# Eight bf16 products of constants at four places of TensorE's queue, and gates, copies and products of two state space layers moved to other engines

## The chip, the cores and the metric

The kernel runs on one Trainium2 chip, as one program on 8 cores that do not talk to each other. Each core has TensorE (PE in the profile, with PEld for its weight loads), VectorE (DVE), ScalarE (ACT), GpSimd (POOL) and the queue of SyncE (SP), which starts the transfers. The metric is the device time of the slowest of the 8 cores, in microseconds; less is better.

## The reference, cut to what matters

The input is 64 sequences of 125 frames with 128 features, padded to 128 frames and put together by 8: 16 tokens of 1024 features each, 1024 tokens in all. One row stands for one stage:

```python
x = relu(x @ w1.T + b1) @ w2.T + b2                       # 1024 -> 512 -> 256
for i in range(2):                                        # encoder layers, 8 heads
    x = x + attention(_ln(x)) @ wo[i].T + bo[i]
    x = x + relu(_ln(x) @ ffw1[i].T + ffb1[i]) @ ffw2[i].T + ffb2[i]
h = x
h = h + latent_attention(_layernorm(h))                   # 16 heads, causal
h = h + qlinear(gelu(qlinear(_layernorm(h), w1, b1)), w2, b2)   # 256 -> 1024 -> 256
    # qlinear: x and w rounded to 127 steps of max(abs(.)), one maximum over the whole tensor
z = _layernorm(h)
for i in range(2):                                        # state space layers, of z
    xs, res = split(rmsnorm(z) @ Wi.T + bi)               # 256 -> 512 + 512
    u = silu(depthwise_conv1d(xs, 5 taps))
    dlt, B, C = split(u @ Wx.T)                           # 64 + 16 + 16
    delta = softplus(dlt @ Wdt.T + bdt)
    s_t = exp(delta_t * A) * s_(t-1) + (delta_t * u_t) * B_t    # 16 states of 512 channels
    y_t = sum over states (s_t * C_t) + u_t * D
    z = z + (y * silu(res)) @ Wo.T + bo
h = h + rmsnorm(z)
h = h + mixture_of_depths(_layernorm(h))                  # the best 8 of 16 tokens of a sequence get an MLP of 1024
```

## The kernel before, in words

The order of the work is written out by hand, engine by engine, in two blocks. Each engine has its own function in each block, and counted semaphores (`wait_ge`, `then_inc`) tie them together. At the end of a block every engine drains and meets the others, and only then does the next block begin (L310 to L318).

*The shared block.* The rounding in `qlinear` needs a maximum over all tokens, so every core computes all 1024 tokens of the first stages, in two groups A and B of 512. A core's own 8 sequences, 128 tokens, come first in its group A. In the MLP the f32 operands are split into a high and a low part: ACT writes the high ones (L1102 for a weight tile, L1107 for a token tile), DVE the low ones (L782), and `mlp_hidden` on PE (L433) makes three products of the parts per output tile (`PART_PAIRS`: high by high, high by low, low by high), four output tiles per step. For the first step, weight and token tile have one semaphore, and PE waits for both low parts. The last stage is the rounded MLP: DVE quantises the tokens (`quantise`, L940 and L942, one call for each group), then the second weight (`quantise_weight(1)`), PE expands to 1024 features (L659), ACT takes the gelus (L1212, 16 tiles of 128x512), DVE follows with the maxima of what is there (six reductions, L1056, of four, four, four, two, one and one tile), and then the scale, the quantising of the core's own 128 tokens, the product L737 and a layer norm follow one after another. POOL clears the conv's padded buffer (L1354) when the token scale is known.

*The own block.* It has the core's own 128 tokens: two state space layers, then the mixture of depths. Features lie on the partitions, four tiles of 128 channels. In a layer, the squares of ACT (L1650) begin the norm; PE turns the tokens (L1422) and makes xs (L1427). The conv of two of the four tiles is made by PE (L1435), that of the other two by DVE taps (L1520, L1523); ACT's Silu gives u (L1664). PE makes the gates' products (L1415, `gates`), then x_proj from u (L1442), and, after DVE's copy (L1580), dt (L1449); ACT makes the softplus of two halves (L1675 to L1679), DVE delta (L1532) and du = delta times u (L1536). PE spreads B and C over the partitions (L1380), in four parts of four states; DVE copies B to SBUF (L1541).

The scan goes in 8 chunks, each of 2 states by 4 channel tiles by 128 tokens: POOL makes a chunk's input, du times B (`chunk_input`, L1497); ACT makes its decays, the exponentials, in PSUM (L1693); DVE scans it (L1553) and weighs it with C (L1560), for the chunks 4 to 6 POOL does that (L1732, `POOL_WEIGHS`), from copies of C that ACT makes (L1699); PE sums the states (L1402, `reduce_states`). Then DVE multiplies with the gate (y, L1595), PE makes the out product (L1467) and DVE adds (L1599). ACT takes the gates' Silus (L1668) directly after u's, in the table set that Silu needs, and loads the other set then (L1670).

In the mixture of depths L1474 turns the tokens again, L1479 is its first product, in two halves of 16 instructions. A product of f32 operands stands in the trace as two instructions; in the rows of an engine's order below it counts once.

## Time and profile before

| | us |
|---|---|
| median of 3 runs (lowest, highest) | 393.25 (393.06, 406.67) |
| the profiled execution's own time | 392.64 |
| its span, on core 1, the slowest | 390.7 |
| spans of the eight cores | 387.0 to 390.7 |
| PE busy | 301.0 (77%) |
| DVE busy | 256.7 (66%) |
| ACT busy | 184.3 (47%) |
| POOL busy | 72.1 (18%) |

The profile shows one execution on the slowest core, all times counted from the start of its span. The busy shares are means over stages with different limits; the trace of a stage tells which engine others wait for there. In a row of the timeline the first two numbers are start and duration, and a bracket at the end holds the engine's idle time just before and what ended it. PEclk is the TensorE clock that was granted, as a share of 2.4 GHz.

### The profile page before, as it was taken

The numbers are of one execution on the slowest core, as the hardware profiler recorded it, in microseconds if no ns is written. First come the engines' busy times: TensorE is split into PE (matmuls) and PEld (weight loads), VectorE is DVE, ScalarE is ACT, GpSimd is POOL, SyncE is SP. The second block draws the span as 40 slices with busy tenths as digits, with TensorE's granted clock in tenths as the row PEclk, the third lists the DMA queues.
The fourth block names the chain that finished last, engine by engine and source line by source line (L and its number), as shares of the span: only waits on it lengthen the run. The fifth ranks groups of instructions, "written<-read, shape, count | busy, mean of one in ns | idle before, by whom it ended". The sixth has DMA issues, their size and how long they took to land. (4 is left out here: it accounts for less than half of the span.)

```text
span 390.7 us, 7383 instructions; the slowest of 8 cores (387.0 to 390.7 us)
## 1 busy us (share of the span) xinstructions
PE 301.0 (77%) x3124; PEld 236.7 (61%) x3124; DVE 256.7 (66%) x435; ACT 184.3 (47%) x386; POOL 72.1 (18%) x44
## 2 busy tenths in 40 slices
PE   0999999999589998499996555752986668876755
PEld 0888896977465787375465444211975458755554
DVE  1525766869747857849348989873469854698541
ACT  2422648356534657424552213672286813849122
POOL 0000000022000102000007000100049920498300
PEclk9999999999979999989999555595699998969978
DMA  7999920300045300000000000110000000000000
GB/s 160 265 278 283 270 96 2 109 2 2 2 167 174 123 10 3 2 0 0 3 2 5 3 4 0 39 68 2 0 2 0 1 0 2 2 2 0 0 0 13
DMA packets 9104, 20.46 MB, mean 52 GB/s; under 512 B 2220, under 2 KB 3886, under 8 KB 8176
## 3 DMA queue, kind: packets, MB, share of 16 engines
q1 hardware_dynamic: 9072, 20.00, 17.5%
q8 instruction: 24, 0.39, 0.4%
q14 instruction: 8, 0.07, 0.1%
HBM read 19.87 MB, written 0.13 MB: 51 GB/s over the span
## 5 line engine op out<-in xcount | busy, mean ns | idle before, releaser
L433 PE MATMUL banks<-rounded_group 128*128 128x512 f32 x192 | 45.9, 402 | 9.5 <-DVE rounded_group L782 9.5
L433 PEld LDWEIGHTS banks<-rounded_group 128*128 128x128 f32 x192 | 37.3, 195 | 17.4 <-DVE rounded_group L782 9.5
L1402 PE MATMUL banks<-group,kept 128*128 128x256 f32 x128 | 33.8, 413 | 18.1 <-DVE group L1560 10.1
L1497 POOL TENSOR_TENSOR group<-encoder,group 128x1024 f32<-128x1024 f32 x16 | 37.1, 2353 | 28.5 <-DVE encoder L1536 28.5
L1402 PEld LDWEIGHTS banks<-group,kept 128*128 128x128 f32 x128 | 24.6, 201 | 25.6 <-DVE group L1560 12.7
L1693 ACT ACTIVATE banks<-encoder,kept 128x120 f32<-128x120 f32 x128 | 37.3, 347 | 5.2 <-DVE group L1553 5.2
L1553 DVE TENSOR_TENSOR_SCAN group<-banks,group 128x1024 f32<-128x1024 f32 x16 | 36.5, 2285 | 4.2 <-ACT banks L1693 3.1
L782 DVE TENSOR_TENSOR rounded_group<-first,rounded_group 128x512 fp32r<-128x512 f32 x24 | 15.4, 688 | 25.3 <-ACT rounded_group L1102 20.8
L483 PE MATMUL banks<-kept,group 128*128 128x128 f32 x96 | 18.7, 322 | 7.7 <-DVE group L771 7.7
L495 PE MATMUL banks<-rounded_group,rounded_first 128*128 128x512 f32 x64 | 21.4, 405 | 1.6 <-ACT rounded_group L1130 1.6
L771 DVE TENSOR_SCALAR group<-kept 128x256 f32<-128x256 f32 x48 | 16.6, 408 | 8.6 <-ACT kept L1081 8.6
L483 PEld LDWEIGHTS banks<-kept,group 128*128 128x128 f32 x96 | 13.2, 158 | 13.4 <-DVE group L771 12.2
L1316 POOL TENSOR_TENSOR kept<-kept,encoder 128x1024 f32<-128x1024 f32 x4 | 8.6, 2138 | 62.8 <-PE banks L495 56.0
L757 DVE BATCH_NORM_STATS2 kept<-kept 128x6 f32<-128x256 f32 x48 | 18.1, 418 | 0.8
L445 PE MATMUL banks<-encoder,group 128*128 128x256 f32 x64 | 17.2, 429 | 1.8 <-ACT group L1176 1.8
L445 PEld LDWEIGHTS banks<-encoder,group 128*128 128x128 f32 x64 | 13.9, 223 | 4.5 <-issue 2.3
L1165 ACT ACTIVATE group<-group 128x1024 f32<-128x1024 f32 x8 | 8.5, 1059 | 16.0 <-DVE group L826 16.0
L1380 PEld LDWEIGHTS banks<-encoder,kept 128*128 128x128 f32 x128 | 15.7, 196 | 0.3
L1102 ACT ACTIVATE rounded_group<-first 128x512 fp32r<-128x512 f32 x8 | 5.0, 631 | 22.8 <-PE banks L433 15.6
L884 DVE TENSOR_TENSOR kept<-kept,banks 128x512 f32<-128x512 f32 x16 | 10.9, 679 | 7.4 <-PE banks L445 7.4
L1380 PE MATMUL banks<-encoder,kept 128*128 128x128 f32 x128 | 15.7, 280 | 0.0
L495 PEld LDWEIGHTS banks<-rounded_group,rounded_first 128*128 128x128 f32 x64 | 12.0, 188 | 6.1 <-issue 2.2
(205 smaller groups left out, 635.4 us busy)
## 6 DMA issues: line engine op xcount, KB each, us to landing
first<-tok_x SPq DMA_DIRECT2D x16, 256.0 KB, 8.9
first<-tok_w SPq DMA_DIRECT2D x8, 256.0 KB, 7.6
weights<-ffn_w SPq DMA_DIRECT2D x2, 1024.0 KB, 14.0
weights<-mod_w SPq DMA_DIRECT2D x2, 1024.0 KB
first<-mam_in SPq DMA_DIRECT2D x2, 1024.0 KB
encoder<-enc_wqkv SPq DMA_DIRECT2D x2, 768.0 KB
weights<-mla SPq DMA_DIRECT2D x1, 1024.0 KB, 10.1
first<-mam_out SPq DMA_DIRECT2D x2, 512.0 KB
```

The source lines that it names most:

```text
L433: ins = pe.matmul(ps[:, 4 * g + t, :], m.w1_split[:, k % W1_SLOTS, w, t * P:(t + 1) * P], m.x_split[g][:, k % X_SLOTS, x, :], start=(k == ...
L445: ins = pe.matmul(ps[:, 4 * g + bank + t // 2, (t % 2) * D:(t % 2 + 1) * D], src(k)[:, t * P:(t + 1) * P], w(k), start=(k == 0), stop=(k = ...
L483: ins = pe.transpose(ps[:, bank + f, t * P:(t + 1) * P], m.z[g][:, t, f * P:(f + 1) * P], m.ident)
L495: return pe.matmul(ps[:, banks[i], :], wqkv(l, w)[:, k, i * P:(i + 1) * P], m.hT_parts[g][x][:, k, :], **ends)
L757: own.step(v.bn_stats(m.stats[:, g, t, :], tiles_of(m, g)[:, t, :]))
L771: v.tensor_scalar(m.z[g][:, t, :], tiles_of(m, g)[:, t, :], m.mv[:, g, t, 0:1], m.rstd[:, g, t:t + 1], ALU.subtract, ALU.mult).then_inc(s[ ...
L782: v.tensor_tensor(parts[:, 1, :], whole, parts[:, 0, :].bitcast(F32), ALU.subtract).then_inc(s["low_part"], 1)
L1380: ins = pe.matmul(ps[:, bank, j * P:(j + 1) * P], m.ident[:, row:row + 1].broadcast_to((P, P)), m.xd_all, start=True, stop=True)
L1402: ins = pe.matmul(bank, m.ident, m.work[:, n, j].rearrange("p m t -> p (m t)"), start=False, stop=(part == PARTS - 1 and j == CH - 1))
L1497: return eng.tensor_tensor(m.work[:, n], spread(m.du[:, HALF * half:HALF * (half + 1), :], 1, CH), spread(m.b_rows[:, part], 2, HALF), ALU ...
L1553: v.tensor_tensor_scan(w, flat(ps[:, first:last, :]), w, 0.0, ALU.mult, ALU.add).then_inc(s["scanned"], 1)
L1693: ins = act.activation(steps_of(decay[:, j, i, :])[:, :, 1:T], steps_of(m.delta[:, k, :])[:, :, 1:T], ACT.Exp, scale=m.decay_rate[:, l, k, ...
```

## The change

*Products of constants.* `keep_warm` issues eight bf16 products of 128x128 by 128x512, the identity times a spread constant, whose result nobody reads. They stand at four places of PE's queue: behind the last product of the shared block, at the start of the own block, and behind the out product of each of the two layers. The operands are there long before, and no semaphore is waited for.

*MLP start.* The first token tile has its own semaphore, so that ACT splits the first weight tile when that alone is there. For the first step PE makes the four products of high by high parts when the high parts are done, and the eight others when the low ones are.

*Rounded MLP.* DVE quantises the second weight between two steps of the latent attention, which also releases its buffer to the next weight's transfer on SP. The padded buffer is cleared when group B is quantised. The maxima come in nine reductions: pairs, and two single tiles at the end.

*State space layers.* The gates' products go to PE's queue ahead of the reduction of chunk 4, into one bank, and wait for a C copy; ACT's Silus of them go behind the last decays, between two table loads. POOL makes du, half by half, between the chunk inputs; of the first chunk's input POOL makes one half and DVE the other. DVE makes delta ahead of the first B copy, and ACT makes the B copies of parts 2 and 3, behind the first chunk's decays. `skip` on PE waits for those.

```diff
+MAXIMA = ((A, 2, 2), (A, 4, 2), (A, 6, 2), (A, 8, 2), (B, 2, 2), (B, 4, 2), (B, 6, 2), (B, 7, 1), (B, 8, 1))
...
-                sp.dma_start(m.x[:, A, k, :], dram["tok_x"][:, A, k, :]).then_inc(w1_in[k], 16)
+                sp.dma_start(m.x[:, A, k, :], dram["tok_x"][:, A, k, :]).then_inc(w1_in[k] if k else s["x_first"], 16)
...
+        def mlp_hidden_first():
+
+            pe.wait_ge(s["high_part"], 2)
+            for w, x in PART_PAIRS:
+                if w + x:
+                    pe.wait_ge(s["low_part"], 2)
+                for t in range(MLP_HT):
+                    ins = pe.matmul(ps[:, 4 * A + t, :], m.w1_split[:, 0, w, t * P:(t + 1) * P],
+                                    m.x_split[A][:, 0, x, :], start=(w + x == 0), stop=False)
+            ins.then_inc(s["slice_used"][A], 1)
...
-        mlp_hidden(steps[:-1])
+        mlp_hidden_first()
+        mlp_hidden(steps[1:-1])
...
         ins.then_inc(s["ffn_sum"], 1)
+        keep_warm(pe, m, 1, 8)
+
+def keep_warm(pe, m, bank, n):
+
+    for _ in range(n):
+        pe.matmul(m.ps[:, bank, :], m.ident16, spread(m.same_seq, 1, 16), start=True, stop=True)
...
         odd_keys(A)
+        quantise_weight(1)
         latent_keys(B)
...
             v.wait_ge(s["hT"][g], DT * (FFN_NORM + 1))
             quantise(flat(m.hT[g]), 2, flat(m.xq[g]), s["x_q"][g])
-        quantise_weight(1)
-        for n, (g, upto, tiles) in enumerate(((A, 4, 4), (A, 8, 4), (B, 4, 4), (B, 6, 2), (B, 7, 1), (B, 8, 1))):
+        for n, (g, upto, tiles) in enumerate(MAXIMA):
             v.wait_ge(s["a"][g], upto)
             own.step(v.tensor_reduce(m.a_parts[:, n:n + 1], flat(m.hidden[g][:, upto - tiles:upto, :]), AX, ALU.max,
...
-                    act.wait_ge(w1_in[k], 32)
+                    act.wait_ge(w1_in[k], 32 if k else 16)
                     if k >= W1_SLOTS:
                         act.wait_ge(s["slice_used"][B], k - W1_SLOTS + 1)
                     act.activation(m.w1_split[:, k % W1_SLOTS, 0, :], m.w1[:, k, :], ACT.Copy).then_inc(s["high_part"], 1)
+                    if k == 0:
+                        act.wait_ge(s["x_first"], 16)
...
-        pool.wait_ge(s["x_scale"], 1)
+        pool.wait_ge(s["x_q"][B], 1)
...
-        def gates(l, half):
-            for k in range(HALF * half, HALF * (half + 1)):
+        def gates(l):
+
+            pe.wait_ge(s["c_copied"], len(COPIED_C) * l + 1)
+            for k in range(KT):
                 for f in range(DT):
-                    ins = pe.matmul(ps[:, GATE_BANKS[half], k % HALF * P:(k % HALF + 1) * P], m.w_in[:, l, f, INNER + k * P:INNER + (k + 1) * P],
+                    ins = pe.matmul(ps[:, GATE_BANK, k * P:(k + 1) * P], m.w_in[:, l, f, INNER + k * P:INNER + (k + 1) * P],
                                     m.h_hT[:, f, :], start=(f == 0), stop=(f == DT - 1))
             ins.then_inc(s["gate_sum"], 1)
 
+        keep_warm(pe, m, 5, 8)
         for l in range(LAYERS):
...
                 ins.then_inc(s["conv_sum"], 1)
-            gates(l, 0)
-            gates(l, 1)
             for k in range(KT):
...
 
-            pe.wait_ge(s["gate"], KT * (l + 1))
             for k in range(KT):
...
-            pe.wait_ge(s["b_rows"], PARTS * (l + 1))
+            pe.wait_ge(s["b_late"], 2 * (l + 1))
             skip(l)
             for n in range(CHUNKS):
                 if n % 2 == 0 and n // 2 + 1 >= 2 and n // 2 + 1 < PARTS:
                     c_rows(l, n // 2 + 1)
+                if n == POOL_WEIGHS[0]:
+                    gates(l)
                 reduce_states(l, n)
             for half in range(2):
...
                     ins = pe.matmul(ps[:, OUT_BANK, 0:D], m.y[:, k, :], m.w_out[:, l, k, :],
                                     start=(k == 0), stop=(k == KT - 1))
             ins.then_inc(s["o_sum"], 1)
-
+            keep_warm(pe, m, 5, 8)
...
-def chunk_input(eng, m, n):
+def chunk_input(eng, m, n, first=0, last=CH):
 
     part, half = n // 2, n % 2
-    return eng.tensor_tensor(m.work[:, n], spread(m.du[:, HALF * half:HALF * (half + 1), :], 1, CH),
-                             spread(m.b_rows[:, part], 2, HALF), ALU.mult)
+    return eng.tensor_tensor(m.work[:, n, first:last], spread(m.du[:, HALF * half:HALF * (half + 1), :], 1, last - first),
+                             spread(m.b_rows[:, part, first:last], 2, HALF), ALU.mult)
...
-            v.wait_ge(s["delta"], 2 * l + half + 1)
-            v.wait_ge(s["u"], KT * (l + 1))
-            v.tensor_tensor(halves(m.du, half), halves(m.delta, half), halves(m.u, half), ALU.mult).then_inc(s["du"], 1)
...
             v.tensor_copy(m.xd[0:RANK + ROWS, :], ps[0:RANK + ROWS, TURN_BANK, 0:P]).then_inc(s["x"], 1)
+            step_sizes(l, 0)
             keep_b_rows(l, (0,))
-            step_sizes(l, 0)
             step_sizes(l, 1)
             keep_b_rows(l, (1,))
-            v.wait_ge(s["b_rows"], PARTS * l + 2)
+            v.wait_ge(s["b_rows"], 2 * l + 2)
             zero_starts(l, 1)
-            keep_b_rows(l, (2, 3))
+            v.wait_ge(s["du"], 2 * l + 1)
+            chunk_input(v, m, 0, CH // 2, CH).then_inc(s["own_input"], 1)
+            v.wait_ge(s["own_input"], l + 1)
             for n in range(CHUNKS):
...
-            for k in range(KT):
-                act.wait_ge(s["gate_sum"], 2 * l + k // HALF + 1)
-                act.activation(m.gate[:, k, :], ps[:, GATE_BANKS[k // HALF], k % HALF * P:(k % HALF + 1) * P], ACT.Silu,
-                               bias=m.cols[:, l, B_IN + KT + k:B_IN + KT + k + 1]).then_inc(s["gate"], 1)
...
                 ins.then_inc(s["decay"], 1)
+                if n == 0:
+                    for late in (2, 3):
+                        act.wait_ge(s["b_sum"], PARTS * l + late + 1)
+                        act.activation(flat(m.b_rows[:, late]), ps[:, B_BANKS[late], :], ACT.Copy).then_inc(s["b_late"], 1)
...
                                    ACT.Copy).then_inc(s["c_copied"], 1)
+            act.preload_act_table_set("silu_and_others")
+            act.wait_ge(s["gate_sum"], l + 1)
+            for k in range(KT):
+                act.activation(m.gate[:, k, :], ps[:, GATE_BANK, k * P:(k + 1) * P], ACT.Silu,
+                               bias=m.cols[:, l, B_IN + KT + k:B_IN + KT + k + 1]).then_inc(s["gate"], 1)
+            act.preload_act_table_set("natural_log_exp_and_others")
...
-            pool.wait_ge(s["du"], 2 * l + 2)
+            pool.wait_ge(s["u"], KT * (l + 1))
             for n in range(CHUNKS):
-                pool.wait_ge(s["b_rows"], PARTS * l + n // 2 + 1)
-                chunk_input(pool, m, n).then_inc(s["input"], 1)
+                if n < 2:
+                    some = slice(HALF * n, HALF * (n + 1))
+                    pool.wait_ge(s["delta"], 2 * l + n + 1)
+                    pool.tensor_tensor(m.du[:, some], m.delta[:, some], m.u[:, some], ALU.mult).then_inc(s["du"], 1)
+                    pool.wait_ge(s["du"], 2 * l + n + 1)
+                if n < 4:
+                    pool.wait_ge(s["b_rows"], 2 * l + n // 2 + 1)
+                else:
+                    pool.wait_ge(s["b_late"], 2 * l + n // 2 - 1)
+                chunk_input(pool, m, n, 0, CH if n else CH // 2).then_inc(s["input"], 1)
```

PE's queue around the end of the shared block (L737 is the ffn product, the branches are the two blocks' ends and starts) and the first layer up to the B and C rows, before:

```order
L737 MATMUL banks<-weights,group 128x256 x8
L310 UNCONDITIONAL_BRANCH
L1374 UNCONDITIONAL_BRANCH
L1422 MATMUL banks<-kept,encoder 128x128 x2
L1427 MATMUL banks<-encoder,first 128x128 x8
L1435 MATMUL banks<-encoder,first 128x128 x10
L1415 MATMUL banks<-encoder,first 128x128 x8
L1442 MATMUL banks<-encoder,first 96x128 x4
L1449 MATMUL banks<-encoder,first 128x128 x4
L1380 MATMUL banks<-encoder,kept 128x128 x24
```

And after (L750 is now the ffn product, L757 the products of constants, L1452 xs, L1460 the conv, L1465 x_proj, L1471 dt, L1402 the B and C rows):

```order
L750 MATMUL banks<-weights,group 128x256 x8
L757 MATMUL banks<-kept 128x512 x8
L311 UNCONDITIONAL_BRANCH
L1396 UNCONDITIONAL_BRANCH
L757 MATMUL banks<-kept 128x512 x8
L1447 MATMUL banks<-kept,encoder 128x128 x2
L1452 MATMUL banks<-encoder,first 128x128 x8
L1460 MATMUL banks<-encoder,first 128x128 x10
L1465 MATMUL banks<-encoder,first 96x128 x4
L1471 MATMUL banks<-encoder,first 128x128 x4
L1402 MATMUL banks<-encoder,kept 128x128 x24
L1432 MATMUL banks<-encoder,first 128x128 x4
```

Eight products now stand ahead of the drain and eight ahead of the transposes, and the gates' products between conv and x_proj are gone from here.

DVE's queue from the copy of x_proj to the first scan, before (L1532 is delta, L1536 du, L1541 a B copy, L1553 the scan, L1560 the weighing):

```order
L1546 MEMSET banks 128x64
L1580 COPY encoder<-banks 96x128
L1541 COPY group<-banks 128x512
L1532 SCALAR_TENSOR_TENSOR encoder<-banks,encoder 128x256
L1536 TENSOR_TENSOR encoder<-encoder 128x256
L1532 SCALAR_TENSOR_TENSOR encoder<-banks,encoder 128x256
L1536 TENSOR_TENSOR encoder<-encoder 128x256
L1541 COPY group<-banks 128x512
L1546 MEMSET banks 128x64
L1541 COPY group<-banks 128x512 x2
L1553 SCALAR_TENSOR_TENSOR group<-banks,group 128x1024
L1560 TENSOR_TENSOR group<-group,banks 128x1024
```

And after (L1556 is delta, L1562 a B copy, L1521 the half of the first input, L1574 the scan, L1581 the weighing):

```order
L1567 MEMSET banks 128x64
L1601 COPY encoder<-banks 96x128
L1556 SCALAR_TENSOR_TENSOR encoder<-banks,encoder 128x256
L1562 COPY group<-banks 128x512
L1556 SCALAR_TENSOR_TENSOR encoder<-banks,encoder 128x256
L1562 COPY group<-banks 128x512
L1567 MEMSET banks 128x64
L1521 TENSOR_TENSOR group<-encoder,group 128x512
L1574 SCALAR_TENSOR_TENSOR group<-banks,group 128x1024
L1581 TENSOR_TENSOR group<-group,banks 128x1024
```

Both du products and two of four B copies are gone from DVE, delta's first half has passed the first copy, and half an input stands ahead of the first scan.

POOL's queue in the first layer, before (L1722 is the bias, L1497 the eight inputs, L1732 the weighings):

```order
L1722 TENSOR_TENSOR encoder<-encoder,first 128x256
L1497 TENSOR_TENSOR group<-encoder,group 128x1024 x8
L1732 TENSOR_TENSOR group<-group 128x1024 x3
L1722 TENSOR_TENSOR encoder<-encoder,first 128x256
L1497 TENSOR_TENSOR group<-encoder,group 128x1024 x8
```

And after (L1758 is du):

```order
L1751 TENSOR_TENSOR encoder<-encoder,first 128x256
L1758 TENSOR_TENSOR encoder<-encoder 128x256
L1521 TENSOR_TENSOR group<-encoder,group 128x512
L1758 TENSOR_TENSOR encoder<-encoder 128x256
L1521 TENSOR_TENSOR group<-encoder,group 128x1024 x7
L1769 TENSOR_TENSOR group<-group 128x1024 x3
```

du's two halves stand ahead of and behind POOL's half of the first input.

## Rows read from the trace of the kernel before

**Rows 1.** Windows by stage, core 1: window, length, each engine's busy us, PEclk, DMA.

```profile
262.80:272.80 10.00, 2.45 (x10) 1.54 (x10) 3.98 (x12) 1.94 (x7) 0.00 (x0) 0.50 0.01 2
...
274.10:277.80 3.70, 3.70 (x17) 3.70 (x18) 0.42 (x1) 0.00 (x0) 0.00 (x0) 0.50 0.00 0
...
280.00:291.00 11.00, 10.62 (x94) 10.34 (x93) 5.43 (x15) 9.81 (x29) 2.44 (x2) 1.00 0.01 1
```

**Rows 2.** The chain that ended last, both layers: start, us, engine, output, line, count.

```profile
274.08 3.78 PE banks L1427 x16
...
281.07 1.79 PE banks L1415 x16
...
282.86 0.89 PE banks L1442 x8
...
291.01 2.30 DVE group L1553
...
294.48 2.29 DVE group L1553
...
324.09 3.68 PE banks L1427 x16
...
331.80 0.89 PE banks L1442 x8
```

**Rows 3.** Timeline around the start of the mixture of depths, PE.

```profile
374.68 0.44 PE L1474 MATMUL banks<-kept,group 128*128 128x128 f32 x2 [4.36 <-DVE group L1608]
...
375.99 3.78 PE L1479 MATMUL banks<-group,weights 128*128 128x128 f32 x16 [0.87 <-DVE group L1616]
```

**Rows 4.** Timeline of the MLP's start.

```profile
7.47 0.63 ACT L1102 ACTIVATE rounded_group<-first 128x512 fp32r<-128x512 f32 x1 [5.45 <-DMA first<-tok_x]
...
8.13 1.29 DVE L782 TENSOR_TENSOR rounded_group<-first,rounded_group 128x512 fp32r<-128x512 f32 x2 [8.13 <-ACT rounded_group L1102]
...
9.48 10.82 PE L433 MATMUL banks<-rounded_group 128*128 128x512 f32 x38 [9.48 <-DVE rounded_group L782]
```

**Rows 5.** Timeline of POOL's memset and the tokens' quantising.

```profile
245.59 1.10 POOL L1354 MEMSET encoder<- 128x640 f32 x1 [33.16 <-DVE kept L1049]
...
246.16 1.08 DVE L942 TENSOR_SCALAR group<-group 128x1024 bf16<-128x1024 f32 x1
...
247.93 0.69 DVE L942 TENSOR_SCALAR group<-group 128x1024 bf16<-128x1024 f32 x1
```

**Rows 6.** Timeline of the rounded MLP's end and the own block's start.

```profile
248.49 11.67 ACT L1212 ACTIVATE group<-banks,kept 128x512 f32<-128x512 f32 x16 [3.38 <-PE banks L659]
...
257.51 4.60 DVE L1056 TENSOR_REDUCE kept<-group 128x1 f32<-128x2048 f32 x4 [0.39 <-ACT group L1212]
...
265.70 1.87 PE L737 MATMUL banks<-weights,group 128*128 128x256 bf16 x8 [2.12 <-DVE group L942]
...
269.44 0.41 DVE L1074 TENSOR_SCALAR encoder<-kept 128x256 f32<-128x256 f32 x1 [0.60 <-ACT kept L1081]
...
271.28 0.42 ACT L1650 ACTIVATE encoder<-encoder 128x256 f32<-128x256 f32 x1 [1.87 <-PEq L318]
...
272.87 0.69 PE L1422 MATMUL banks<-kept,encoder 128*128 128x128 f32 x2 [5.31 <-DVE encoder L1566]
```

**Rows 7.** Timeline of the layers, ACT, POOL and PE.

```profile
283.54 1.28 ACT L1670 ACT_TABLE_LOAD   x1
...
287.26 4.65 ACT L1693 ACTIVATE banks<-encoder,kept 128x120 f32<-128x120 f32 x16
...
288.56 18.54 POOL L1497 TENSOR_TENSOR group<-encoder,group 128x1024 f32<-128x1024 f32 x8 [14.93 <-DVE encoder L1536]
...
321.62 0.42 ACT L1650 ACTIVATE encoder<-encoder 128x256 f32<-128x256 f32 x1 [8.59 <-DVE encoder L1599]
...
323.13 0.44 PE L1422 MATMUL banks<-kept,encoder 128*128 128x128 f32 x2 [2.08 <-DVE encoder L1566]
...
330.62 0.70 ACT L1664 ACTIVATE encoder<-encoder,kept 128x128 f32<-128x128 f32 x2 [0.21 <-DVE encoder L1523]
```

10 lines of the change are left out of this document (5 added, 5 removed).

## The prediction

> **What bounds the kernel now.** All eight cores run the same program and end within 4 us of each other, so the sum is made on core 1, the slowest. Its profiled execution took 392.64 us, of which 1.94 lie outside the span; the median of the runs shown is 393.25, so 0.6 is added at the end.
>
> I read the windows by stage first [rows 1]. The granted TensorE clock is 0.50 (1.2 GHz) around the end of the shared part, where PE is busy 2.45 us out of 10, and in the first products of state space layer 0, where it is busy all the time. Between 280 and 291 us it is as busy and has 1.00 (2.4 GHz).
>
> The chain that ended last says what that clock costs [rows 2]: 16 products L1427 take 3.78 and 3.68 us in the two layers, while L1415, 16 products of the same shape behind them, take 1.79. Four product groups of layer 0 stand in this chain without a gap, so PE is on the path from the norm to x_proj. Behind it the scans on DVE set the pace, one every 3.47 us. In the tail, L1474 starts after 4.36 us in which PE had nothing to do, and the 16 products L1479 behind it take 3.78 again [rows 3].
>
> **The change part by part.**
>
> *MLP start.* PE starts at 9.48, when DVE's two low parts are done (8.13 + 1.29) [rows 4]. It will need only the high parts: ACT's first starts at 7.47 and takes 0.63, so a second behind it ends at about 8.73. PE then has four more products to do while the low parts are made, and is busy without a pause afterwards (38 products in 10.82 us): the start is worth 0.7. If the weight tile lands well ahead of the token tile, ACT's first split comes earlier too: -1.4; if the early products run at half the clock: -0.4. I take **-0.7**.
>
> *Memset and weights.* POOL's memset (1.10 at 245.59) lies beside L942, which takes 1.08 there and 0.69 the next time, for the same tile shape [rows 5]. PE's expanding products wait for the first L942. Moved behind the second, the memset meets no quantising of tokens: **-0.4**; the bound is 0, if DVE is as slow there for another reason. The second weight's quantising now comes ahead of the latent keys of group B. Its two passes, each over twice L942's tile, are some 2.8 us of DVE. DVE waits for PE there, so part of it is free, and PE reads the copy behind it later in its queue: I charge nothing, and up to 1.0 without that cover. It also starts SP's next weight transfer earlier, in a stretch without other transfers, and nobody waits for that one until the tail.
>
> *Maxima.* ACT's last gelu ends at 248.49 + 11.67 = 260.16, DVE's last maximum at 257.51 + 4.60 = 262.11 [rows 6]: DVE lags by 1.95, because its four last reductions come in pieces that pile up. Pairs ahead of the two singles leave one single and part of another behind the last gelu, some 0.9: **-1.0**, with 0 and -1.4 as bounds.
>
> *Place 1, the barrier.* L737, eight products of 256 columns, takes 1.87 at the half clock and ends at 267.57 [rows 6]. Eight of 512 columns take 3.7 at that clock, so PE reaches its Drain at 271.3, or 271.0 if the clock rises on the way. DVE, the last to arrive so far, ends at 269.44 + 0.41 = 269.85, and the next block begins 1.4 later (271.28). With PE as the last, and 1.0 to 1.4 from there on, the block begins 0.5 to 1.3 later: **+0.9**.
>
> *Place 2, the own start.* At the full clock eight products take 1.87. PE is first wanted at 272.87, 1.59 after the block's begin [rows 6]: **+0.3**. At the half clock they take 3.7: +2.2. I take the full clock: place 1 has kept PE at work until the barrier, and its pause is then 1.4 us instead of 5.31.
>
> *Layer 0.* With the full clock L1427 takes 1.79 instead of 3.78, -2.0, and the two transposes L1422 0.44 (as in layer 1 [rows 7]) instead of 0.69, -0.2. From L1427's end (277.86) to x_proj's (282.86 + 0.89 = 283.75) it is 5.89 now. The gates' products leave this stretch, and what ends last in it is then ACT's last Silu. Layer 1 shows that distance at the full clock: L1427 ends at 327.77, the last Silu at 330.62 + 0.70 = 331.32 [rows 2, 7], and a quarter of x_proj's 0.89 follows: 3.8. So -2.1, and **-4.3** in all.
>
> *First scan, in both layers.* The first scan starts at 291.01, 7.26 after x_proj, behind POOL's first input (288.56 + 2.32 = 290.88). Decay 0, half of ACT's 4.65, was ready at 289.6 [rows 7]. With du on POOL, half of the first input each on POOL and DVE, and two B copies gone from DVE, the input comes ahead of the decay: -1.3. ACT's two B copies (at most 0.73 each, as a gelu of that shape, 11.67 / 16 [rows 6]) go ahead of decay 1, which then ends about when the second scan wants it: +0.15. **-1.15** per layer, with -1.3 and 0 as bounds.
>
> *Layer 1.* L1427: -1.9. From its end to x_proj's, 331.80 + 0.89 - 327.77 = 4.9, to 3.8: -1.1. First scan: -1.15. **-4.15.** Place 3 (1.87) starts behind the layer's last product, ahead of 321.2, since ACT's squares at 321.62 wait for it through DVE; PE is next wanted at 323.13 [rows 7]: it fits.
>
> *Gates.* PE's 1.79 us go ahead of the reduction of chunk 4, where PE waits for POOL's weighing. ACT's four Silus (1.4, by 0.70 for two) and two table loads of 1.28 go behind the last decay, into an idle time of 8.59 ahead of 321.62 [rows 7]. Nothing is charged; if the y product came to wait for them, it would be up to 1.3 per layer.
>
> *Tail.* Place 4 shortens PE's pause from 4.36 to about 2.5. If that keeps the clock up, L1479's first half gains 2.0 and its second about 1.2; if not, nothing. A pause of 2.08 ahead of layer 1 was followed by the half clock. So it lies on the edge: **-1.0**, with 0 and -3.2 as bounds.
>
> The sum: -0.7 - 0.4 - 1.0 + 0.9 + 0.3 - 4.3 - 1.15 - 4.15 - 1.0 = -11.5. 392.64 - 11.5 + 0.6 = **381.7**.
>
> **The rivals.**
>
> 1. *The products stand in PE's way.* The clock rises only behind places 1 and 2. Place 1 then costs 1.3, place 2 2.2, and layer 0 keeps its slow L1427 and transposes: 0.4 + 1.9 + 2.2 = 4.5 worse, **386.2**. For it: the stretch ahead of place 1 is at 0.50. Against: 16 products of 512 columns almost in a row. Chance 0.17.
>
> 2. *DVE and POOL hold each other up at the first input.* DVE's half input is made while POOL makes the second half of du. L942 grew from 0.69 to 1.08 beside POOL's memset; if here one waits for the whole of the other, some 0.7 as L942's length, it is 0.7 per layer: **383.1**. For it: that row. Against: the memset and L942 are other instructions, and the inputs may be early enough to lose 0.7. Chance 0.08. The Trainium skill has this as a rule against the change: "SBUF — State Buffer", section "Who interferes with whom", says that a VectorE instruction with two SBUF inputs and a GpSimd instruction that reads SBUF shut each other out for their whole length. By it this rival would be the forecast; no row of before has such a pair side by side.
>
> 3. *The moved work becomes the wait.* POOL, with du ahead of its inputs, is last for the first or second scan, or ACT's copies push decay 1. The 1.15 is lost and up to 1.25 more per layer: **384 to 386.5**. For it: POOL's 2.32 per input is the longest step there. Against: its first input is only half as long. Chance 0.09.
>
> 4. *It doesn't do what it says.* The clock still falls at all four places. Of the sum, 2.2 in layer 0, 1.9 in layer 1 and 1.0 in the tail are lost, and place 1 costs 0.4 more: **387.2**. For it: in layer 1 the clock fell after a pause of only 2.08. Against: the products fill just these pauses. Chance 0.05.
>
> 5. *POOL sets the pace of the scans: slower than before.* POOL makes 8 inputs per layer at 2.32 (18.54 / 8), DVE takes one every 3.47: 1.15 of slack. If DVE's work holds each input up by a scan's 2.3, a step takes 4.6, 1.15 more, over 16 chunks 18: **400**. It decides from 0.72 per chunk beyond the slack (16 x 0.72 = 11.5), where all gains are eaten. Against: the 8 inputs run beside the same scans now. Chance 0.03.
>
> **How the numbers follow.** The forecast has 0.58. Its own range: down by 2.2 (tail), 0.7 (start), 0.4 (barrier) and 0.4 (maxima) to 378; up by 1.0 (tail), 1.0 (weights) and 0.4 (memset) to 384.1. Rival 2 lies inside it; rival 1 is taken in, and rival 3 with it: **377.9 to 386.3**, which leaves out rivals 4 and 5 and the corners. A measurement of this kernel tells about 2% from no change: 385.4. Below that lie the forecast and rival 2 (0.66), two thirds of rival 3 (0.06) and a third of rival 1 (0.05): 0.77. Rival 5 reaches over 401.1 with 0.02; 0.21 lies between.
>
> **What would show it.** PE starts at about 8.8. DVE's last maximum ends 0.9 behind the last gelu. The eight products ahead of the barrier take 3.4 to 3.7, those behind it 1.8. L1427's products take 1.8 in both layers at a granted clock of 1.00. x_proj ends 3.8 behind them, and the first scan starts 6.1 behind x_proj and waits for ACT's decay, not for an input. The y product doesn't wait for the gate. It is wrong if L1427's products stay at 3.7, if the first scan waits for POOL, or if the scans come further apart than 3.47.

## The result and the profile after

| | before | changed |
|---|---|---|
| median, us | 393.15 | 382.19 |
| lowest to highest, 4 runs each | 391.90 to 406.67 | 380.78 to 382.56 |
| profiled execution | 392.64, span 390.7 | 380.78, span 378.9 |

The ratio is 0.9725, with an interval of 0.9686 to 0.9763. The forecast was 381.7, in a range of 377.9 to 386.3. In many executions of the kernel before and of the experiments some cores, below called disturbed, had a lower mean granted clock and took some 10 us more, most of it ahead of the rounded MLP, so below kernels are compared by the distance between two events within one core's trace, which repeats to 0.1 us wherever PE's clock does, and their whole times only where this is said.

Each stage below is read on the slowest core of the profiled execution: core 1 before, core 4 after. The chain that ended last has xs (now L1452) at about 2.07 and 2.06 us where it had 3.78 and 3.68 [rows 2], the first scans (L1574) at 283.99 and 329.11, and the first product of the last MLP (L1503) at 3.78 as before:

```profile
271.94 2.07 PE banks L1452 x16
...
283.99 2.30 DVE group L1574
...
317.07 2.06 PE banks L1452 x16
...
329.11 2.30 DVE group L1574
...
364.84 3.78 PE banks L1503 x16
```

The start of the MLP, as a timeline. ACT splits the weight tile at 3.87, when it alone is there, and the token tile at 4.75; PE starts at 5.43 instead of 9.48 [rows 4]. At 11.57 it has stood still for 0.66 because the next step's low parts are not ready:

```profile
3.87 0.63 ACT L1122 ACTIVATE rounded_group<-first 128x512 fp32r<-128x512 f32 x1 [1.85 <-DMA first<-tok_w]
...
4.75 0.63 ACT L1129 ACTIVATE rounded_group<-first 128x512 fp32r<-128x512 f32 x1 [0.24 <-DMA first<-tok_x]
...
5.43 5.49 PE L434 MATMUL banks<-rounded_group 128*128 128x512 f32 x12 [5.43 <-ACT rounded_group L1129]
...
11.57 4.62 PE L445 MATMUL banks<-rounded_group 128*128 128x512 f32 x19 [0.66 <-DVE rounded_group L802]
```

The rounded MLP's end. The memset now starts at 247.16, and neither L962 meets it (0.69 both). DVE's last reduction ends at 251.74 + 7.76 = 259.50, 1.09 after the last gelu (246.91 + 11.50 = 258.41); before it was 1.95 [rows 6]. The first group of products ends at 267.89, after DVE's last step (267.15), and the own block begins 1.40 later; the second group takes 1.89:

```profile
244.96 0.69 DVE L962 TENSOR_SCALAR group<-group 128x1024 bf16<-128x1024 f32 x1
...
246.35 0.69 DVE L962 TENSOR_SCALAR group<-group 128x1024 bf16<-128x1024 f32 x1
...
246.91 11.50 ACT L1234 ACTIVATE group<-banks,kept 128x512 f32<-128x512 f32 x16 [3.00 <-PE banks L671]
...
247.16 0.63 POOL L1376 MEMSET encoder<- 128x640 f32 x1 [36.20 <-DVE group L962]
...
251.74 7.76 DVE L1076 TENSOR_REDUCE kept<-group 128x1 f32<-128x1024 f32 x7 [0.30 <-ACT group L1234]
...
263.00 1.86 PE L750 MATMUL banks<-weights,group 128*128 128x256 bf16 x8 [2.12 <-DVE group L962]
...
264.66 3.23 PE L757 MATMUL banks<-kept 128*128 128x512 bf16 x8
...
266.74 0.41 DVE L1094 TENSOR_SCALAR encoder<-kept 128x256 f32<-128x256 f32 x1 [0.60 <-ACT kept L1101]
...
269.29 0.42 ACT L1673 ACTIVATE encoder<-encoder 128x256 f32<-128x256 f32 x1 [2.59 <-PEq L319]
269.31 1.89 PE L757 MATMUL banks<-kept 128*128 128x512 bf16 x8 [1.42 <-PEq L319]
```

Layer 0 up to the first scan, and the pauses behind the layers. The scan waits for ACT's decays, after 0.30 of idle time of DVE; before, it waited for POOL [rows 2, 7]. POOL's first half of du takes 0.73, its second 1.18; DVE's half input takes 0.90 beside POOL's half input and that second half. The last row is the pause of PE ahead of the last MLP:

```profile
276.84 0.70 ACT L1687 ACTIVATE encoder<-encoder,kept 128x128 f32<-128x128 f32 x2 [0.20 <-DVE encoder L1547]
...
281.07 0.73 POOL L1758 TENSOR_TENSOR encoder<-encoder 128x256 f32<-128x256 f32 x1 [9.43 <-DVE encoder L1556]
...
281.54 2.36 ACT L1712 ACTIVATE banks<-encoder,kept 128x120 f32<-128x120 f32 x8
...
281.88 1.27 POOL L1521 TENSOR_TENSOR group<-encoder,group 128x512 f32<-128x512 f32 x1
...
282.79 0.90 DVE L1521 TENSOR_TENSOR group<-encoder,group 128x512 f32<-128x512 f32 x1
283.10 1.18 POOL L1758 TENSOR_TENSOR encoder<-encoder 128x256 f32<-128x256 f32 x1
...
283.99 2.29 DVE L1574 TENSOR_TENSOR_SCAN group<-banks,group 128x1024 f32<-128x1024 f32 x1 [0.30 <-ACT banks L1712]
...
363.53 0.69 PE L1498 MATMUL banks<-kept,group 128*128 128x128 f32 x2 [2.64 <-DVE group L1631]
```

In the windows of the same core, the granted clock is 1.00 in both stretches of xs, and 0.50 in the first products of the last MLP, whose PE pause is now 2.64 [rows 1, 3]:

```profile
271.90:275.70 3.80, 3.76 (x33) 3.77 (x34) 2.06 (x8) 0.37 (x1) 0.00 (x0) 1.00 0.00 0
...
317.00:321.00 4.00, 3.92 (x35) 3.93 (x36) 2.25 (x9) 0.37 (x1) 0.00 (x0) 1.00 0.02 4
363.50:368.60 5.10, 4.45 (x20) 4.05 (x20) 1.24 (x4) 0.83 (x1) 0.88 (x1) 0.50 0.00 0
```

### The profile page after: what moved, and what is told of

Same layout as the page of the kernel before. It is cut to its first block and busy times, and to the rows that moved or that the text cites. A ratio compares the mean times of both kernels' runs of the same rounds, so it can differ in the third digit from the quotient of the medians.

```text
span 378.9 us, 7453 instructions; the slowest of 8 cores (372.8 to 378.9 us)
## 1 busy us (share of the span) xinstructions
PE 304.2 (80%) x3155; PEld 234.1 (62%) x3156; DVE 255.3 (67%) x432; ACT 191.0 (50%) x394; POOL 73.9 (20%) x48
## 5 line engine op out<-in xcount | busy, mean ns | idle before, releaser
L1424 PE MATMUL banks<-group,kept 128*128 128x256 f32 x128 | 31.4, 390 | 13.9 <-DVE group L1581 9.9
L445 PE MATMUL banks<-rounded_group 128*128 128x512 f32 x180 | 41.3, 390 | 0.7 <-DVE rounded_group L802 0.7
L445 PEld LDWEIGHTS banks<-rounded_group 128*128 128x128 f32 x180 | 33.6, 188 | 8.3 <-DVE rounded_group L802 1.4
L1574 DVE TENSOR_TENSOR_SCAN group<-banks,group 128x1024 f32<-128x1024 f32 x16 | 36.4, 2283 | 3.6 <-ACT banks L1712 3.5
L1424 PEld LDWEIGHTS banks<-group,kept 128*128 128x128 f32 x128 | 23.2, 189 | 20.8 <-DVE group L1581 12.3
L1521 POOL TENSOR_TENSOR group<-encoder,group 128x1024 f32<-128x1024 f32 (+1 forms) x16 | 35.0, 2222 | 0.3
L802 DVE TENSOR_TENSOR rounded_group<-first,rounded_group 128x512 fp32r<-128x512 f32 x24 | 15.5, 688 | 23.5 <-ACT rounded_group L1122 20.8
L777 DVE BATCH_NORM_STATS2 kept<-kept 128x6 f32<-128x256 f32 x48 | 18.1, 418 | 0.8
L457 PE MATMUL banks<-encoder,group 128*128 128x256 f32 x64 | 16.1, 409 | 1.8 <-ACT group L1198 1.8
L554 PE MATMUL banks<-group 128*32 128x128 f32 x256 | 10.6, 327 | 7.7 <-ACT group L1192 7.2
L1351 POOL TENSOR_TENSOR first<-kept 128x640 f32<-128x640 f32 x4 | 5.0, 1257 | 56.2 <-DVE group L846 55.9
L1159 ACT ACTIVATE group<-banks,encoder 128x512 f32<-128x512 f32 x16 | 11.8, 782 | 8.1 <-PE banks L495 7.9
L457 PEld LDWEIGHTS banks<-encoder,group 128*128 128x128 f32 x64 | 13.1, 211 | 4.1 <-issue 2.3
```

The source lines that it names most:

```text
L445: ins = pe.matmul(ps[:, 4 * g + t, :], m.w1_split[:, k % W1_SLOTS, w, t * P:(t + 1) * P], m.x_split[g][:, k % X_SLOTS, x, :], start=(k == ...
L457: ins = pe.matmul(ps[:, 4 * g + bank + t // 2, (t % 2) * D:(t % 2 + 1) * D], src(k)[:, t * P:(t + 1) * P], w(k), start=(k == 0), stop=(k = ...
L777: own.step(v.bn_stats(m.stats[:, g, t, :], tiles_of(m, g)[:, t, :]))
L802: v.tensor_tensor(parts[:, 1, :], whole, parts[:, 0, :].bitcast(F32), ALU.subtract).then_inc(s["low_part"], 1)
L1159: ins = act.activation(m.hT[g][:, f, :], bank, ACT.Identity, bias=m.enc_cols[:, l, at + 2 + f:at + 3 + f], scale=m.enc_cols[:, l, at + f:a ...
L1424: ins = pe.matmul(bank, m.ident, m.work[:, n, j].rearrange("p m t -> p (m t)"), start=False, stop=(part == PARTS - 1 and j == CH - 1))
```

## The experiments

The distances in this table run between the starts of two rows on the same core: the transposes (L1422 in the kernel before), DVE's copy of x_proj (L1580), the first scan (L1553), and, for the first and the last lines, the ends of ACT's last gelu, of DVE's last maximum and of L737, and the end of the core's span. Each entry is what the cores have in the profiled execution; (n) is the number of cores.

| us | before | changed | no products | products alone | neither products nor gate move |
|---|---|---|---|---|---|
| last gelu to last maximum | 1.95 | 1.10 | 1.10 | 1.95 | 1.10 |
| ffn product's end to own block | 3.71 | 3.71 to 4.81 | 3.71 | 3.79 to 4.81 | 3.71 |
| own block to its transposes | 1.59 | 1.75 | 1.59 | 1.75 | 1.59 |
| layer 0: transposes to x_proj copy | 10.53 to 11.05 | 7.04 | 9.08 | 7.88 | 9.74 to 11.14 |
| x_proj copy to first scan | 7.24 | 5.88 | 5.88 | 7.24 | 5.88 |
| layer 1: transposes to x_proj copy | 9.41 to 9.58 | 7.10 | 7.10 (6), 8.41 (2) | 7.94 | 9.57 (6), 7.95 (2) |
| last transposes to the end | 14.5 (6), 16.1 (2) | 14.7 to 15.9 | 14.7 to 15.5 | 14.5 to 15.5 | 15.0 to 15.8 |
| ffn product's end to the end, mean | 121.6 | 114.2 | 115.3 | 118.2 | 118.5 |

**No products.** The four calls are taken out of the changed kernel.

```diff
-        keep_warm(pe, m, 1, 8)
-        keep_warm(pe, m, 5, 8)
-            keep_warm(pe, m, 5, 8)
```

> The changed kernel without its four groups of eight products of constants; all moves of gates, copies and products stay. Theory (the products hold the clock): xs takes about 3.7 us again in both layers at a granted clock of 0.50 (+2.0 and +1.7), the two transposes a bit more, the block begins 0.7 earlier and the first transposes 0.2 earlier still, the tail changes by under 1: about 385.2 in all, 3 slower than the changed kernel. Rival (the clock holds because the moved work lets PE wait less, and the products are idle weight): xs stays near 2.0 us, and the kernel gains the 0.9 of places 1 and 2: about 381.3.

xs in layer 0 is back at 3.78, but in layer 1 it stays at 2.05 on six cores of eight, without any product of constants and after the same pause of 2.07. On core 0 (transposes and xs of layer 0, then of layer 1):

```profile
266.84 0.69 PE L1446 MATMUL banks<-kept,encoder 128*128 128x128 f32 x2 [5.30 <-DVE encoder L1586]
268.04 3.78 PE L1451 MATMUL banks<-encoder,first 128*128 128x128 f32 x16 [0.52 <-DVE encoder L1588]
...
313.91 0.44 PE L1446 MATMUL banks<-kept,encoder 128*128 128x128 f32 x2 [2.07 <-DVE encoder L1586]
314.87 2.05 PE L1451 MATMUL banks<-encoder,first 128*128 128x128 f32 x16 [0.52 <-DVE encoder L1588]
```

From the ffn product to the end it is 1.1 longer than the changed kernel, not 3. Its one execution without disturbed cores took 382.45, within the changed kernel's 380.78 to 382.56. The theory holds for layer 0 and falls for layer 1, except on cores 4 and 5 (8.41 instead of 7.10).

**Products alone.** The kernel before with the same four calls added.

```diff
+        keep_warm(pe, m, 1, 8)
+        keep_warm(pe, m, 5, 8)
+            keep_warm(pe, m, 5, 8)
```

> The kernel before with the four groups of products added and nothing else changed. Theory: xs takes 2.0 us in both layers instead of 3.8 and 3.7, the conv behind it in layer 0 runs at the full clock, the barrier costs 0.7 and place 2 0.2: some 3.5 faster than before, about 389.6. Rival (products do not matter): no gain and 0.9 lost, about 394.

xs takes 2.05 in both layers on all cores, and the stretch from the ffn product to the end is 3.4 shorter than before: 118.2 against 121.6. Here the products do what the theory says, on these distances; by whole times the ratio to the kernel before is 0.989 (0.981 to 0.998), less than the 2% that count as a change. So products and gate move are not additive: each alone brings layer 1's clock up, the products on all eight cores, the moved gates on six.

**Neither products nor gate move.** The kernel without products, and the gates' products back between conv and x_proj, with dt waiting for the gates and ACT's Silus behind those of u.

```diff
                 ins.then_inc(s["conv_sum"], 1)
+            gates(l, 0)
+            gates(l, 1)
...
-                if n == POOL_WEIGHS[0]:
-                    gates(l)
...
+            pe.wait_ge(s["gate"], KT * (l + 1))
```

> The same without any product of constants. Without them but with the gates moved, xs in layer 1 still took 2.05 us on six of eight cores. Theory (the gates' 1.95 us among the reductions is what keeps the clock up ahead of layer 1): here xs takes 3.5 to 3.7 again in layer 1 on most cores, and the stretch of reductions before it shows clock 0.50 or the fall after it. Rival (the earlier start of the block against the clock's phase, or the other moves, do it): xs in layer 1 stays at 2.05 on most cores.

xs in layer 1 is slow again on six of eight cores. The rows of PE ahead of it, on core 2 of this kernel, show a fall of the clock on the way: 2.13 us without work ahead of chunk 4's reduction, and the 16 instructions behind it take 5.41.

```profile
302.53 5.41 PE L1423 MATMUL banks<-group,kept 128*128 128x256 f32 x16 [2.13 <-POOL group L1765]
...
315.66 0.44 PE L1444 MATMUL banks<-kept,encoder 128*128 128x128 f32 x2 [2.07 <-DVE encoder L1585]
316.62 3.60 PE L1449 MATMUL banks<-encoder,first 128*128 128x128 f32 x16 [0.52 <-DVE encoder L1587]
```

In the kernel without products (core 0), where the gates' 16 products fill that pause, 0.35 of it is left, and the same 16 instructions take 1.99 twice:

```profile
298.49 1.95 PE L1438 MATMUL banks<-encoder,first 128*128 128x128 f32 x16
300.79 1.99 PE L1423 MATMUL banks<-group,kept 128*128 128x256 f32 x8 [0.35 <-POOL group L1768]
303.10 1.99 PE L1423 MATMUL banks<-group,kept 128*128 128x256 f32 x8 [0.32 <-POOL group L1768]
```

So it is the move of the gates, all that differs between these two kernels, that brings most cores the fast xs in layer 1, as far as one trace of each can tell. How it does so is argued and not shown. For it: the six cores with this fall are the six with a slow xs, and cores 4 and 6 have neither. Against: the clock is back on all cores for the last two reductions (1.99 and 1.89), the pause ahead of layer 1 is 2.07 in both kernels, and in the kernel before six cores have no such fall and a slow xs all the same.

**Gates back, products kept.** The same edit as above in the changed kernel.

> The changed kernel with the gates' products back between conv and x_proj, dt waiting for the gates, and ACT's Silus of them back behind those of u; the rest stays. Theory: PE's conv ends 1.3 ahead of the last Silu of u, so of the gates' 1.79 only some 0.5 to 1.0 delay x_proj, and ACT's gate Silus delay the table load by 1.3: from x_proj to the first scan up to 0.4 more. Each layer 1.0 to 1.4 longer: about 384.6. Rival (the gates were hidden there): no change.

From the transposes to the x_proj copy it is 7.88 in layer 0 and 7.94 in layer 1 on all cores, 0.84 more than the changed kernel in each; from there to the first scan it is 5.88, no more. At the full clock the gates delay x_proj by 0.84, and their Silus delay nothing. That is a little less than was expected. Five of the cores have the fall at chunk 4's reduction here too, and a fast xs in layer 1 all the same; here place 3 stands in the pause ahead of that.

**The first input whole on POOL.**

```diff
-            v.wait_ge(s["du"], 2 * l + 1)
-            chunk_input(v, m, 0, CH // 2, CH).then_inc(s["own_input"], 1)
-            v.wait_ge(s["own_input"], l + 1)
...
-                chunk_input(pool, m, n, 0, CH if n else CH // 2).then_inc(s["input"], 1)
+                chunk_input(pool, m, n).then_inc(s["input"], 1)
```

> The changed kernel with the whole first chunk input on POOL and none of it on DVE. Theory 1 (DVE's half input and POOL's second half of du hold each other up; there du's half took 1.18 instead of 0.73 and the half input 0.90): without the half input, the second half of du takes 0.73 again; the first scan then waits for POOL's first input of 2.35, which ends 0.3 to 0.5 later than the decay, so the first scan starts 6.3 after x_proj instead of 5.9 and each layer is 0.4 longer: 383. Theory 2 (du's second half is slow for a reason of its own): it stays at 1.18.

Both halves of du take 0.73 now, and the scan waits for POOL's input; it starts 6.24 after the x_proj copy on the six undisturbed cores, 0.36 later than in the changed kernel. Core 0:

```profile
277.48 0.73 POOL L1755 TENSOR_TENSOR encoder<-encoder 128x256 f32<-128x256 f32 x1 [9.43 <-DVE encoder L1556]
...
278.29 2.36 POOL L1521 TENSOR_TENSOR group<-encoder,group 128x1024 f32<-128x1024 f32 x1
...
280.60 0.73 POOL L1755 TENSOR_TENSOR encoder<-encoder 128x256 f32<-128x256 f32 x1
280.76 2.29 DVE L1574 TENSOR_TENSOR_SCAN group<-banks,group 128x1024 f32<-128x1024 f32 x1 [1.46 <-POOL group L1521]
```

So DVE's half input and POOL's du do hold each other up when they meet: du is 0.45 longer, of the 0.59 that DVE's half input lies beside it (283.10 to 283.69). DVE's half input, at 0.90, is 0.21 longer than DVE's product of the same shape from two SBUF tiles where POOL has nothing to do, in the changed kernel:

```profile
226.54 0.69 DVE L942 TENSOR_TENSOR kept<-kept,group 128x512 f32<-128x512 f32 x1
```

"SBUF — State Buffer", section "Who interferes with whom", in the Trainium skill says that such a pair excludes each other for the whole instruction; these rows fit that, without showing that it is the whole instruction. In the changed kernel both halves of the input are done before the decay (282.79 + 0.90 = 283.69, against 281.54 + 2.36 = 283.90), so it costs nothing.

**No products ahead of the barrier.**

```diff
-        keep_warm(pe, m, 1, 8)
```

> The changed kernel without the eight products ahead of the barrier; the three other places stay. Theory (place 1 lets place 2 run at the full clock): the own block begins 0.7 earlier, but its eight products take 3.4 to 3.8 instead of 1.9, so the first transposes come 1.9 later after the block's begin, and part of xs still runs at the half clock: 1.2 to 3 slower than the changed kernel, 383.4 to 385.2. Rival (place 2 alone is enough): xs at 2.0, the 0.7 is gained: 381.5.

The own block begins 3.71 after the ffn product on all cores, but then its eight products take 3.2 to 3.6, and two cores have xs at 3.78. From the ffn product's end to the x_proj copy it is 14.6 in the mean against 13.3 in the changed kernel: 1.3 slower. Core 2, with place 2 behind 3.73 us without work:

```profile
269.77 3.57 PE L756 MATMUL banks<-kept 128*128 128x512 bf16 x8 [3.73 <-PEq L319]
...
274.28 3.78 PE L1451 MATMUL banks<-encoder,first 128*128 128x128 f32 x16 [0.52 <-DVE encoder L1588]
```

Place 1 costs the barrier up to 1.1, and is what makes place 2 short.

**A longer group behind layer 1.**

```diff
-            keep_warm(pe, m, 5, 8)
+            keep_warm(pe, m, 5, 18 if l else 8)
```

> The changed kernel with 18 products in place of 8 behind the second layer, which at the full clock take 3.85 us and end just before PE is next wanted. Theory (eight leave a pause of 2.6 us, long enough for the clock to fall): the first product of the last MLP takes 1.8 to 2.0 in its first half instead of 3.78 and some 1.8 in its second instead of 2.5: up to 2.5 faster than the changed kernel, about 379.9. Rival 1 (the fall is not to do with this pause): no change, 382.2. Rival 2 (the products run at half the clock and stand in the way): 7.7 us, up to 4 slower, 386.

18 products take 4.06 and end 0.46 before PE is wanted. The first product of the last MLP takes 2.05 and 2.03 on every core, and the stretch from the last transposes to the end 13.1 instead of 14.7 to 15.9. Core 0:

```profile
358.99 4.06 PE L757 MATMUL banks<-kept 128*128 128x512 bf16 x18
363.51 0.44 PE L1498 MATMUL banks<-kept,group 128*128 128x128 f32 x2 [0.46 <-DVE group L1631]
364.82 2.05 PE L1503 MATMUL banks<-group,weights 128*128 128x128 f32 x16 [0.88 <-DVE group L1639]
...
366.85 2.03 PE L1503 MATMUL banks<-group,weights 128*128 128x128 f32 x16
```

Eight products were too few on most cores: place 4 as it was left 2.6 us without work, and the clock fell. But not always: over the traces of the eight kernels with eight products there, nine of 64 cores have the same pause, the full clock behind it and a tail of 13.1. Core 5 of the kernel without place 1 is one:

```profile
363.58 0.44 PE L1497 MATMUL banks<-kept,group 128*128 128x128 f32 x2 [2.63 <-DVE group L1630]
364.89 2.05 PE L1502 MATMUL banks<-group,weights 128*128 128x128 f32 x16 [0.87 <-DVE group L1638]
```

**Bridges in the rounded MLP.** With the longer tail, ten products ahead of the second maximum's transpose, and seven behind its broadcast.

```diff
+        keep_warm(pe, m, 1, 10)
         largest(3, s["a_most"], s["a_turned"], s["a_top"], s["a_all"])
+        keep_warm(pe, m, 1, 7)
```

> The changed kernel with 18 products behind the second layer, and two more groups in the pauses of PE in the rounded MLP: ten products ahead of the transpose for the second maximum, seven behind the broadcast of it. Theory (the half clock in the MLP's end comes from these two pauses of 2.9 and 2.1 us): L750's eight products take 0.95 instead of 1.87, place 1's eight 1.9 instead of 3.2 to 3.6 and end before DVE does, so the own block begins 8.9 us after the last gelu instead of 10.2 to 11.2; with the tail's 2.2, some 3.8 faster than the changed kernel: 378.4 on an undisturbed die. Rival (the ten products run at the half clock or are still running when the maximum is ready): the maximum's transpose starts up to 1.3 late, and nothing is gained there: 380 to 381.5.

The ffn product takes 1.03 instead of 1.86 (1.21 on the two disturbed cores), and place 1 no longer delays the barrier (3.72). But place 1 then ends early: on the six other cores PE stands still for 2.01 ahead of the own block, and on four of them place 2 takes 2.9 to 3.5, on two 1.89. Core 3:

```profile
263.00 1.03 PE L752 MATMUL banks<-weights,group 128*128 128x256 bf16 x8 [0.50 <-DVE group L964]
263.87 1.89 PE L759 MATMUL banks<-kept 128*128 128x512 bf16 x8
267.77 3.32 PE L759 MATMUL banks<-kept 128*128 128x512 bf16 x8 [2.01 <-PEq L319]
```

From the last gelu to the x_proj copy it is 18.0 on these two and up to 20.9 on another. Half of the theory holds: with the two pauses filled the ffn product and place 1 run at the full clock, but a new pause of two microseconds is followed by slower products on most cores.

**The pause closed.** As above, and 11 products instead of eight ahead of the barrier.

```diff
-        keep_warm(pe, m, 1, 8)
+        keep_warm(pe, m, 1, 11)
```

> The changed kernel with the two groups of products in the rounded MLP's pauses (ten and seven), 11 instead of eight ahead of the barrier, and 18 behind the second layer. Theory (what spoiled the own block's start with eight was the two idle microseconds between place 1's early end and the barrier): with 11, PE's pause is 1.4 to 1.5 again, place 2 takes 1.9 and xs 2.05 on all cores; from the last gelu to the first x_proj copy it is 18.1 us where the changed kernel has 19.2 to 20.0, the tail is 2.2 shorter: 3.8 to 4 faster than the changed kernel, 378.3 on an undisturbed die, ratio to the kernel before 0.963. Rival (the clock falls by its own beat whatever fills the pauses): place 2 takes 2 to 3.5 on some cores as it did with eight, and only the tail's 2.2 and some 0.6 are gained: 379.5.

All eight cores agree now: place 2 takes 1.89, xs 2.05, and from the last gelu to the x_proj copy it is 18.1. Core 2, from place 1 to xs:

```profile
260.11 2.54 PE L759 MATMUL banks<-kept 128*128 128x512 bf16 x11
264.08 1.89 PE L759 MATMUL banks<-kept 128*128 128x512 bf16 x8 [1.43 <-PEq L319]
...
266.70 2.05 PE L1454 MATMUL banks<-encoder,first 128*128 128x128 f32 x16 [0.52 <-DVE encoder L1591]
```

**The changed kernel again,** on the same chip as the version above.

> The changed kernel again, as it is, beside the version above, on the same chip. Theory: 382 on an undisturbed die and 0.972 of the kernel before; the version above is 1% faster than it, with xs at 2.05 on all cores in both.

Its one execution without disturbed cores took 382.28. It repeats its distances: on the six undisturbed cores of its trace 19.7 to 19.9 from the gelu to the x_proj copy, where the version above has 18.1, and 15.5 to 15.7 from the last transposes to the end, where that has 13.1. The spans of its undisturbed cores, over 8 executions, are 375.3 to 381.1, in the mean 377.6 (38 spans); those of the version above 371.3 to 376.8, in the mean 374.1 (22 spans, 6 executions). The version above is thus some 3.5 us faster, about 378.5 where the changed kernel has 382.2; no execution of it was without disturbed cores, so that figure is an estimate.

**The MLP's start undone.**

```diff
-        mlp_hidden_first()
-        mlp_hidden(steps[1:-1])
+        mlp_hidden(steps[:-1])
...
-                    act.wait_ge(w1_in[k], 32 if k else 16)
+                    act.wait_ge(w1_in[k], 32)
```

> The changed kernel with the MLP's start as before: one semaphore for the first weight and token tile, and PE waiting for both low parts. Theory: PE starts 2.0 us after the token tile has landed instead of 0.7 after, so at 6.8 to 7.5 where tiles land at 4.8 to 5.5; since in the changed kernel PE then stood still for about 0.7 at 11 us for the second step's low parts, the MLP ends 0.6 to 0.8 later than there, at 58.7 to 59.2. Rival (the early start takes away nothing later): 1.3 later, 59.4. Second rival (PE waits for the transfers soon after anyway): no later, 58.1.

PE starts at 7.03 to 9.68, where the changed kernel on the same chip has 5.39 to 6.08. The hidden products of the MLP end 51.5 after PE's start in the mean, against 52.2: 0.7 of the head start is lost again, as the theory says. On the last core they end at 61.3 instead of 59.0, 2.3 later, more than the theory has, because ACT's first split comes at 5.0 to 7.7, whereas in the changed kernel the token tile's split comes at 4.7 to 5.4. That difference isn't all the edit's: the version with the pause closed, whose MLP starts like the changed kernel's, has the token tile's split at 4.8 to 6.3 on this chip.

**Two semaphores, one wait.** The changed kernel with ACT waiting for both tiles ahead of its first split.

```diff
                     act.wait_ge(w1_in[k], 32 if k else 16)
+                    if k == 0:
+                        act.wait_ge(s["x_first"], 16)
```

> The changed kernel with the first weight and token tile on two semaphores as there, but ACT waiting for both before its first split; PE makes the high by high products first. With one semaphore for both, ACT's first split began at 5.0 to 7.9 over sixteen cores; with two, the token tile's began at 4.7 to 5.9. Theory 1 (the wait for two transfers on one semaphore ends later than the tiles land): with two semaphores ACT's first split begins at 4.7 to 5.4 on all cores, PE at 5.9 to 6.7. Theory 2 (the order in which ACT's early split lets the next work begin, or the landing itself, makes the difference): the first split begins at 5.0 to 7.7 again, PE at 6.2 to 9. In both the MLP ends 51.5 to 52.5 after PE's start.

The first split comes at 4.9 to 7.6, as with one semaphore, so nothing points to the shared semaphore. Whether ACT's early split of the weight tile brings the token tile's forward is open. In all traces together ACT's first split begins at 4.7 to 7.9 where it waits for both tiles (32 cores, median 5.7), and the token tile's at 4.6 to 7.4 where the weight tile is split ahead of it (80 cores, median 5.2).

## Why the forecast came out, step by step

The time (381.7 against 382.19) is right; the parts are not all, and that the sum comes so close is partly luck: the MLP's start, the barrier, the own start and the scans came out better by some 1.2, both layers and the tail worse by as much. With the slowest cores' rows, forecast and measured:

| step | forecast | measured | from |
|---|---|---|---|
| MLP start | -0.7 | -1.2 | group B's transposes ahead of the rounded MLP start at 239.67 instead of 240.88 |
| memset | -0.4 | -0.4 | first gelu 1.58 earlier, 1.21 of it from the start |
| maxima | -1.0 | -0.85 | 1.95 to 1.10 |
| barrier | +0.9 | +0.7 | 3.71 to 4.43 |
| own start | +0.3 | +0.2 | 1.59 to 1.75 |
| layer 0 to x_proj | -4.3 | -3.9 | 10.90 to 7.04 |
| first scans | -2.3 | -2.7 | 7.24 to 5.91 and 5.89 |
| layer 1 to x_proj | -3.0 | -2.5 | 9.58 to 7.10 |
| tail | -1.0 | -0.65 | 16.07 to 15.42 |

The remaining 0.5 or so lies in the gelus (11.67 to 11.50), the stretch from layer 1's first scan to the last transposes (34.73 to 34.42) and the step behind the maxima.

**MLP start.** The term "the start is worth 0.7" was mis-sized. PE starts 4.05 earlier, since the token tile is split at 4.75 where core 1 before had its first split at 7.47; such times differ by up to 3 us between cores and executions. The loss in the second step, which the forecast did not name (0.66 of PE's time), is there. The hidden products end 2.5 earlier (60.99 to 58.47), and 1.2 of that is left at the transposes. The stretch between the two holds the moved quantising of the second weight, charged at nothing: it takes 179.9 on core 1 before and 181.2 on core 4 after, but 180.7 and 179.4 in the mean of eight cores, and differs by 4 us between the cores of one execution. So no cost of that move can be seen, and none is excluded.

**Layers.** xs ran at the full clock in both, as forecast, but takes 2.05 and not 1.79: the chain's 1.79 is what L1415 has left behind the product ahead of it, and in the timeline of the kernel before the same 16 products take 1.95. The distance from its end to x_proj's end is 4.0 (274.01 to 278.05) and not 3.8: the last Silu ends 3.53 behind xs (277.54), as layer 1 showed, but x_proj ends 0.51 behind that and not a quarter of 0.89. The first scans gained some 1.35 each and not 1.15, as the second scan still comes 3.46 behind the first and ACT's two copies delay nothing. y waits for the reduction, not for the gate.

For layer 1 the forecast gave the clock to the products alone. That was wrong: without them the moved gates do it on six cores, and with them and without that move all eight have it. The products are needed there on two cores. The gates' move, costed only as 1.79 us out of PE's way, is worth 0.84 that way and, where there are no products, on most cores 1.6 more through the clock of layer 1.

**Place 4.** "-1.0 on the edge" was mis-sized and, for most cores, had the wrong sign. Core 4 gains 0.65 against core 1 before, but six cores had 14.5 before and all have 14.7 to 15.9 now: eight products leave a pause of 2.6, and the clock falls. They account for 0.3 at most of what the tail is longer, though: its mean over the cores is 14.9 before and with the products alone, 15.2 in the kernel without products and 15.5 in the changed one. What else lengthens it is open.

**The rivals.** Rival 1 partly holds: place 1 runs near the half clock (3.23) and costs its 0.7, but place 2 and xs are at the full one. Rival 2's mechanism is there (1.18 and 0.90) and is hidden behind the decay. Rival 3 needs a whole first input on POOL, and then costs 0.36 per layer. Rival 4's price was wrong: without the products the kernel is some 1 us slower, not 5.5, since most cores keep the clock in layer 1 and places 1 and 2 cost nothing. Rival 5 did not come: seven inputs of POOL take 16.24, 2.32 each, beside the scans, and the first five scans still come 3.46 apart.

So of some 11 us gained, the products of constants, which give the change its name, bring about 1: by the means over the cores they win 2.0 in layer 0 and 0.3 in layer 1, and cost 0.8 at the barrier, 0.2 at the own start and 0.3 in the tail. The other moves bring the rest; of these only the MLP's start, the gates and DVE's half input were undone one by one. In the kernel before, the same products bring 3.4.

## What to carry to other kernels

When two edits cure the same stall, price each alone and both together: the sum of the two is not what they bring. A short group of products in PE's pause pays only if it comes close to the next real product: with 0.3 to 1.4 us of the pause left it did here, with 2.0 to 2.6 left the clock fell on most cores, and an end moved earlier opens a new pause. Real work that the path does not need yet is as good a filler: the gates' move took 0.84 us off the path in each layer.

## What the runs showed of the hardware

- Pauses of PE of 2.0 to 2.6 us were followed by the full clock on some cores and by a fall of it on others. 2.07 ahead of layer 1 was followed by slower products on all eight cores before, and on two of eight without products and with the gates moved; 2.01 ahead of the own block on four of six; 2.6 ahead of the last MLP, with eight products before it, on 55 of 64. Pauses of 1.4 to 1.5 ahead of place 2 were followed by products at the full clock (1.89) on 69 of 72 cores, and the three others were disturbed. The length of the pause alone does not tell which of the two follows.
- POOL's product of 128x256 took 0.73 with no product of two SBUF operands on DVE beside it and 1.18 beside one of 128x512, which took 0.90 instead of 0.69.
